# Keys and values of ctx projected one batch ahead of x in two attention stages

## The chip, the cores and the metric

The kernel runs on one core of a Trainium2 chip. The metric is the device time of one execution in microseconds, as the median of several runs. The engines of the core are TensorE (PE; its weight loads are PEld), VectorE (DVE), ScalarE (ACT), GpSimd (POOL) and SyncE (SP), which here issues most of the DMAs. They run side by side and meet at semaphores. Each executes its own instructions in order.

## The reference

Four layers, each an attention that reads `ctx` and a mixture of experts, on x of 8 batches x 512 tokens x 256 features in float32. The change touches the attentions of layer 1 (causal, no biases) and layer 3 (with biases), both with 16 heads of 16:

```python
x = x + jnp.tanh(g_xattn[1]) * _L1_xattn_ref(_layernorm(x, axis=-1), ctx_1024, ctx_1024, L1_xattn_wq, ...)
x = x + jnp.tanh(g_xattn[3]) * _L3_xattn_ref(_layernorm(x, axis=-1), ctx_1024, ctx_1024, L3_xattn_Wq, ...)

def _L3_xattn_ref(q, k, v, Wq, bq, Wk, bk, Wv, bv, Wo, bo):
    qh = proj(q, Wq, bq)
    kh = proj(k, Wk, bk)
    vh = proj(v, Wv, bv)
    scores = jnp.einsum('bhqd,bhkd->bhqk', qh, kh) / jnp.sqrt(jnp.float32(D_K))
```

The query comes from the normalised x. Key and value come from `ctx`, which is an input and does not change from layer to layer.

## The kernel before

Each layer is a stage of its own, and engines meet at the stage's ends. An attention stage has two parts, each a block at whose end all engines meet again: `projecting_heads`, which the change edits, and `attending`, which it does not.

`head_attention` is called three times: kind "self" (layer 0's feed-forward part), "causal" (layer 1) and "biased" (layer 3). In the trace's names all three are `a_...`. The projecting part of the causal one runs at 1335 to 1455 us, that of the biased one at 2902 to 3023 us.

A batch n is 512 tokens (NT = 4 tiles of 128), with 256 features in NC = 2 halves. Its steps:

- DVE computes statistics of x (`bn_stats`, L770): first the 4 tiles of batch 0, then the `mean_rstd` chain and `norm(0)`, then the 28 tiles of the other batches, again `mean_rstd`, and `norm(1)`. `norm(n)` (L733) writes xn in one of two buffers.
- PE: `turn_x(n)` transposes xn into pX (L598, 8 transposes), ACT copies it to xnT (`turned_x`, L668). `queries(n)` is 8 matmuls of 128x512 into pQ (L586), `keys(n)` 8 of 128x512 into pK (L586), `values(n)` 16 of 128x256 into pC, also called pV (L642). Keys and values read kvT, the transposed ctx, which was kept in DRAM in an earlier stage and is loaded into two buffers: batches 0 and 1 by SP at the stage's start (L545), the others by ACT (L710).
- q and k are stored as three bfloat16 parts. `first` (ACT, L682 with biases, L685 without) writes the first part from PSUM, `rest` (DVE, L749/L753) what is left in float32 and so frees pQ or pK, `second` (ACT, L690) the second part, `third` (DVE, L758) the third. SP stores the parts to DRAM (L550, 3 DMAs of 256 KB for q and 3 for k).
- Values: ACT copies pV into `a.V` (`turned_v`, L694) in the causal kind. In the biased kind DVE adds bv on the way (L814, 4 instructions), and also adds the output bias to x (L807, one per batch).
- For batches 1, 2 and 3 SP then waits for stores to land and issues `load_two_groups`, 14 DMAs (L478) that bring heads for `attending`.

The order on PE is turn_x(0), and then for each n: queries(n), keys(n), turn_x(n+1), values(n). ACT does first q, second k of n-1, second q, first k, turned_x(n+1), and the values' copy. DVE does norm(n+1), rest q, third k of n-1, the output bias, third q, rest k, the values with bv. `first(n, ...)` waits until the stores of batch n-2 have landed, for its parts lie in two buffers.

Of the kernel before, what the change touches and what calls it, by code (L numbers as in the profile page):

```python
# [6 lines left out]
ALU = mybir.AluOpType  # L7
# [122 lines left out]
def batch_of(t, i):  # L130

    return t[bass.ds(i, 1)].rearrange("o p c n -> (o p) c n")
# [351 lines left out]
def projecting_heads(nc, g, sem, a):  # L484
# [19 lines left out]
    with ExitStack() as ctx:  # L504
# [32 lines left out]
        with nc.Block() as block:  # L537
            @block.sync
            def _(sp):
                for dst, src in loads:  # L540
                    sp.dma_start(dst, src).then_inc(s.load, 16)

                if not self_attn:
                    for n in range(2):
                        sp.dma_start(kvT[:, n], batch_of(g.d_ctxT, n)).then_inc(came[n], 16)  # L545
                for n in range(B):
                    for name, parts, ready, order in (("q", qp, s.qd, Q_ORDER), ("k", kp, s.kd, K_ORDER)):
                        sp.wait_ge(ready, n + 1)
                        for m, r in enumerate(order):
                            sp.dma_start(a.d[name][n, :, m].rearrange("c p t -> p c t"), parts[:, n % 2, r]).then_inc(wrote[name][n % 2], 16)  # L550
                    if n in (1, 2):
                        sp.wait_ge(s.wq0 if n == 1 else s.wq1, NW)
                        sp.wait_ge(s.wk0 if n == 1 else s.wk1, NW)
                    if 0 < n <= RING // 2:
                        load_two_groups(sp, a, n - 1)
# [23 lines left out]
            def _(pe):  # L579
# [52 lines left out]
                def values(n):  # L632
# [10 lines left out]
                                                        start=c == 0, stop=c == NC - 1)  # L643
                    last.then_inc(s.v, 1)

                turn_x(0)
                for n in range(B):
                    if self_attn:
                        compressed(n)
                    queries(n)  # L650
                    if self_attn:
                        values(n)
                        if n + 1 < B:
                            turn_x(n + 1)
                    keys(n)
                    if not self_attn:
                        if n + 1 < B:
                            turn_x(n + 1)
                        values(n)

            @block.scalar
            def _(act):
                if biased:
                    act.wait_ge(s.load, 16 * len(loads))

                def turned_x(n):
                    act.wait_ge(s.xT, n + 1)
                    nc.scalar.copy(xnT[:], pX[:]).then_inc(s.xTc, 1)  # L668

                def first(n, p, done, wrote_by):  # L670

                    wait(act, wrote_by[n % 2], NW * (n // 2))
                    q = p is qp
                    if self_attn:
                        act.wait_ge(s.qf if q else s.kf, n + 1)
                        nc.scalar.copy(p[:, n % 2, 0], (qf if q else kf)[:]).then_inc(done, 1)
                        return
                    act.wait_ge(s.q if q else s.k, n + 1)
                    src = pQ if q else pK
                    if biased:  # L680
                        for c in range(NC):
                            last = nc.scalar.activation(p[:, n % 2, 0, c], src[:, c], ACT.Identity,  # L682
                                                        bias=(bq if q else bk)[:, c:c + 1])
                    else:
                        last = nc.scalar.copy(p[:, n % 2, 0], src[:])  # L685
                    last.then_inc(done, 1)

                def second(n, p, rest, ready, done):
                    act.wait_ge(ready, n + 1)
                    nc.scalar.copy(p[:, n % 2, 1], rest[:]).then_inc(done, 1)  # L690

                def turned_v(n):
                    act.wait_ge(s.v, n + 1)
                    nc.scalar.copy(a.V[:, n, :, :, 0:DH], pV.rearrange("p t (h d) -> p t h d", d=DH)).then_inc(s.vc, 1)  # L694

                act.wait_ge(s.const, 1)
                turned_x(0)
                for n in range(B):
                    if self_attn:
                        fill_rows(act, g, 0 if n < 6 else 2, 1024 * (n % 6), 1024)  # L700
                        act.wait_ge(s.cT, n + 1)
                        nc.scalar.copy(kvc[:], pC[:, 0]).then_inc(s.cTc, 1)
                        if n >= 1:
                            second(n - 1, kp, kf, s.kb, s.kc)
                        turned_v(n)
                        if n + 1 < B:
                            turned_x(n + 1)
                    if not self_attn and 0 < n < B - 1:
                        act.wait_ge(s.v, n)
                        act.dma_start(kvT[:, (n + 1) % 2], batch_of(g.d_ctxT, n + 1)).then_inc(came[(n + 1) % 2], 16)  # L710
                    first(n, qp, s.qa, wrote["q"])
                    if not self_attn:
                        if n >= 1:
                            second(n - 1, kp, kf, s.kb, s.kc)
                    second(n, qp, qf, s.qb, s.qc)
                    first(n, kp, s.ka, wrote["k"])
                    if not self_attn and n + 1 < B:
                        turned_x(n + 1)
                    if causal:
                        turned_v(n)  # L720
                second(B - 1, kp, kf, s.kb, s.kc)

            @block.vector
            def _(dve):
# [38 lines left out]
                def turned_by(f, src, table, ready, done, n):  # L763
                    dve.wait_ge(ready, n + 1)
                    nc.vector.tensor_tensor(f[:], src[:], table[:].unsqueeze(1).broadcast_to(wide), ALU.mult
                                            ).then_inc(done, 1)

                for lo, hi in ((0, NT), (NT, B * NT)):
                    for t in range(lo, hi):
                        last = nc.vector.bn_stats(a.w.stats[:, t, :], all_x[:, t, :])  # L770
# [1 line left out]
                    mean_rstd(nc, go, part_of(a.w, lo, hi))  # L772
                    if lo == 0:
                        norm(0)
                dve.wait_ge(s.load, 16 * len(loads))
                if not self_attn:
                    tgate = g.tg[:, 0, a.gate:a.gate + 1]
# [3 lines left out]
                for n in range(B):  # L781
# [17 lines left out]
                        rest(n, kp, s.ka, s.kb)  # L799
                        continue  # L800
                    rest(n, qp, s.qa, s.qb)
                    if n >= 1:
                        third(n - 1, kp, s.kc, s.kd)
                    if biased:
                        dve.wait_ge(s.xn, min(n + 2, B))
                        x = batch(g.x, n)
                        nc.vector.tensor_tensor(x, x, bo[:].unsqueeze(1).broadcast_to([P, NT, D]), ALU.add  # L807
                                                ).then_inc(s.scaled, 1)
                    third(n, qp, s.qc, s.qd)
                    rest(n, kp, s.ka, s.kb)  # L810
                    if biased:
                        dve.wait_ge(s.v, n + 1)
                        for t in range(NT):
                            last = nc.vector.tensor_tensor(a.V[:, n, t, :, 0:DH],  # L814
                                                           pV[:, t].rearrange("p (h d) -> p h d", d=DH),
                                                           bv[:].rearrange("p (h d) -> p h d", d=DH), ALU.add)
                        last.then_inc(s.vc, 1)
                third(B - 1, kp, s.kc, s.kd)


def attending(nc, g, sem, a):
# [2255 lines left out]
```

## Time and profile before

| | us |
|---|---|
| median of 3 runs | 3913.43 (3910.79 to 3918.06) |
| the profiled execution | 3908.63 |
| its span, first to last instruction | 3906.9 |
| mean granted clock of PE in it | 0.916 of full |
| projecting part, causal | 1335.5 to 1455.3 |
| projecting part, biased | 2902.4 to 3022.8 |

All times below are microseconds from the span's start. A granted clock of 1.00 is 2.4 GHz, 0.50 is 1.2 GHz. The projecting parts of the two stages are some 6% of the span together.

### The profile page before, as it was taken

The numbers are of one execution on the slowest core, as the hardware profiler recorded it, in microseconds if no ns is written. First come the engines' busy times: TensorE is split into PE (matmuls) and PEld (weight loads), VectorE is DVE, ScalarE is ACT, GpSimd is POOL, SyncE is SP. The second block draws the span as 40 slices with busy tenths as digits, with TensorE's granted clock in tenths as the row PEclk, the third lists the DMA queues.
The fourth block names the chain that finished last, engine by engine and source line by source line (L and its number), as shares of the span: only waits on it lengthen the run. The fifth ranks groups of instructions, "written<-read, shape, count | busy, mean of one in ns | idle before, by whom it ended". The sixth has DMA issues, their size and how long they took to land. (4 is left out here: it accounts for less than half of the span.)

```text
span 3906.9 us, 60337 instructions
## 1 busy us (share of the span) xinstructions
PE 3308.5 (85%) x21162; PEld 2128.5 (54%) x21162; DVE 2293.1 (59%) x5445; ACT 1494.9 (38%) x2154; POOL 799.8 (20%) x1085
## 2 busy tenths in 40 slices
PE   5698999799999499997599478779978999957993
PEld 5542333488888355665366244368855333336883
DVE  5889888331324657774411477745257988846234
ACT  0145777322233046663121122213414677713441
POOL 0100000011313300000366000014340000026636
PEclk9898999899999799997699799879989999968997
DMA  6173333113246172331544200023537222126776
GB/s 221 49 228 102 104 105 83 74 60 135 97 141 235 46 210 62 73 84 60 148 90 65 57 11 11 6 92 129 164 102 210 51 63 62 42 99 196 231 206 197
DMA packets 280703, 429.84 MB, mean 110 GB/s; under 512 B 45606, under 2 KB 204518, under 8 KB 279014
## 3 DMA queue, kind: packets, MB, share of 16 engines
q1 hardware_dynamic: 174806, 246.75, 22.1%
q0 software_dynamic: 38912, 92.32, 8.4%
q10 hardware_dynamic: 66704, 87.05, 6.4%
q8 instruction: 173, 2.83, 0.3%
q14 instruction: 108, 0.88, 0.1%
HBM read 239.21 MB, written 185.60 MB: 109 GB/s over the span
## 5 line engine op out<-in xcount | busy, mean ns | idle before, releaser
L1123 DVE TENSOR_REDUCE a_nm<-a_pR 128x1 f32<-128x512 f32 (+3 forms) x1536 | 869.9, 618 | 98.3 <-PE a_pR L952 50.4
L1074 ACT ACTIVATE a_P<-a_pST 128x1024 f32<-128x1024 f32 (+3 forms) x768 | 692.6, 916 | 329.9 <-PE a_pST L979 205.6
L952 PE MATMUL a_pR<-a_kl,a_ql 64*128 64x512 bf16 (+3 forms) x1536 | 545.5, 371 | 28.3 <-PEq L537 19.9
L973 PE MATMUL a_pST<-a_ql,a_kl 64*128 64x512 bf16 (+3 forms) x1536 | 425.1, 358 | 1.7 <-ACT a_P L1074 1.3
L979 PE MATMUL a_pST<-a_qr,a_kr 35*128 35x512 bf16 (+3 forms) x1536 | 419.0, 355 | 0.0
L952 PEld LDWEIGHTS a_pR<-a_kl,a_ql 64*128 64x128 bf16 x1536 | 144.4, 94 | 432.6 <-DVE a_nm L1123 245.2
L1020 PE MATMUL a_pO<-a_P,a_V 128*17 128x512 f32 (+3 forms) x3072 | 363.5, 545 | 1.4 <-ACT a_P L1074 1.3
L918 POOL CAST a_mm<-a_nm 128x16 bf16<-128x16 f32 x96 | 20.2, 211 | 1349.1 <-issue 942.9
L2662 PE MATMUL m0s_pY<-m0s_W,m0s_hT 128*128 x768 | 177.2, 385 | 0.2 <-issue 0.2
L979 PEld LDWEIGHTS a_pST<-a_qr,a_kr 35*128 35x128 bf16 x1536 | 142.5, 96 | 57.9 <-issue 1.8
L2121 PE MATMUL m3s_pH<-m3s_W,m3s_xTs 128*128 x704 | 172.1, 388 | 2.0 <-issue 1.9
L1782 DVE TENSOR_SCALAR m1e_y<-m1e_pY,m_gain 128x256 f32<-128x256 f32 x64 | 31.0, 484 | 225.0 <-PE m1e_pY L1744 225.0
L2662 PEld LDWEIGHTS m0s_pY<-m0s_W,m0s_hT 128*128 128x128 f32 x768 | 145.3, 194 | 18.6 <-issue 0.4
L2041 POOL DMA_INDIRECT m3s_yg<-expert_y,m3s_slot x128 | 123.5, 965 | 112.6 <-DMA expert_y<-m3s_ysb 54.5
L2032 POOL DMA_INDIRECT expert_rows<-m3s_xn,m3s_slot x128 | 124.2, 971 | 90.6 <-DVE m3s_slot L1869 52.3
L2121 PEld LDWEIGHTS m3s_pH<-m3s_W,m3s_xTs 128*128 128x128 f32 x704 | 127.9, 194 | 20.5 <-issue 5.5
L2704 ACT ACTIVATE m0s_sg<-m0s_pH 128x256 f32<-128x256 f32 x128 | 48.6, 383 | 220.3 <-PE m0s_pH L2635 220.2
L2635 PE MATMUL m0s_pH<-m0s_W,m0s_xT 128*128 128x256 f32 x512 | 121.4, 398 | 4.3 <-DVE x_all L2801 4.3
L973 PEld LDWEIGHTS a_pST<-a_ql,a_kl 64*128 64x128 bf16 x1536 | 107.1, 94 | 32.8 <-ACT a_P L1074 16.5
L2556 POOL DMA_INDIRECT m0s_yg<-expert_y,m0s_slot x64 | 62.8, 981 | 301.0 <-DMA expert_y<-m0s_ysb 205.3
L2335 DVE TENSOR_TENSOR m3s_h<-m3s_pH,m3s_sg 128x256 f32<-128x256 f32 x88 | 37.1, 423 | 147.3 <-ACT m3s_sg L2219 146.2
L2635 PE MATMUL m0s_pH<-m0s_xT,m0s_Wsi 128*128 128x256 f32 x512 | 117.5, 388 | 4.3 <-DVE m0s_hT L2801 4.3
(542 smaller groups left out, 6716.5 us busy)
## 6 DMA issues: line engine op xcount, KB each, us to landing
a_ql<-a_dq SPq DMA_DIRECT2D x192, 128.0 KB, 3.1
m0s_rows<-expert_rows SPq DMA_DIRECT2D x48, 512.0 KB, 4.1
m3s_rows<-expert_rows SPq DMA_DIRECT2D x88, 256.0 KB, 3.4
expert_y<-m3s_ysb ACTq DMA_DIRECT2D x88, 256.0 KB, 3.6
a_dq<-a_qp SPq DMA_DIRECT2D x72, 256.0 KB, 4.5
a_dk<-a_kp SPq DMA_DIRECT2D x72, 256.0 KB, 2.8
a_kl<-a_dk SPq DMA_DIRECT2D x96, 128.0 KB, 3.3
a_kl<-a_dk SPq DMA_DIRECT2D x192, 64.0 KB, 3.2
```

What stands on the lines that cost most here:

```text
L952: last = nc.tensor.matmul(o[:, 0:keys], a.ql[own_rows(j), slot, j // 2, t * P:(t + 1) * P], a.kl[own_rows(j), slot, j // 2, 0:keys], start ...
L973: nc.tensor.matmul(pST[:, pair, j, lo:S], a.kl[own_rows(j), n % RING, pair, kt * P:(kt + 1) * P], a.ql[own_rows(j), n % RING, pair, lo:S], ...
L979: return nc.tensor.matmul(pST[:, pair, j, lo:S], a.kr[own_rows(j, KM), n % RING, pair, kt * P:(kt + 1) * P], a.qr[own_rows(j, KM), n % RIN ...
L1020: last = nc.tensor.matmul(pO[32 * j:32 * j + VW, lo:S], a.V[:, b, kt, 4 * hg + j, :], Pb[:, k % 2, j, lo:S], start=kt == 0, stop=kt == NT - 1)
L1074: nc.scalar.activation(Pb[:, k % 2, 2 * pair:2 * pair + 2, lo:S], pST[:, pair, :, lo:S], ACT.Exp, scale=float(DH) ** -0.5).then_inc(s.exp, 1)
L1123: nc.vector.tensor_reduce(nm[:, step % 2, t, j:j + 1], bank(unit)[:, 0:keys], AX.X, ALU.max, negate=True).then_inc(s.used_dve, 1)
L2032: nc.gpsimd.indirect_dma_start(used_rows(g.d_rows, p), bass.IndirectOffsetOnAxis(ap=slots.slot[:, j, i:i + 1], axis=0), xn[:, i, :], None) ...
L2041: nc.gpsimd.indirect_dma_start(yg[:, n % GRING], None, used_rows(g.d_y, p), bass.IndirectOffsetOnAxis(ap=slots.slot[:, j, i:i + 1], axis=0 ...
L2121: last = nc.tensor.matmul(pH[:, u % 2, t], xTs[:, n % RX, c, t * P:(t + 1) * P], w1, start=c == 0, stop=c == NC - 1)
L2556: nc.gpsimd.indirect_dma_start(yg[:, n % GRING], None, d_y[p], bass.IndirectOffsetOnAxis(ap=slots.slot[:, j, i:i + 1], axis=0)).then_inc(s ...
L2635: last = nc.tensor.matmul(pH[:, n % 2, k], left, right, start=c == 0, stop=c == NC - 1)
L2662: last = nc.tensor.matmul(pY[:, y % 2, t], hT[:, y % RH, f, t * P:(t + 1) * P], w2, start=f == 0, stop=f == FC - 1)
```

## The change

In the two kinds that attend to ctx, keys(0) and values(0) are projected before x of batch 0 is turned, and in the loop keys and values of n+1 follow turn_x(n+1) during batch n. ACT's and DVE's orders, the loads of kvT and SP's order of stores (k before q) follow suit. DVE takes the rest of k(0), and in the biased kind the values of batch 0, between norm(0) and the 28 statistics. The self kind keeps its order.

```diff
@@ SP
-                    for name, parts, ready, order in (("q", qp, s.qd, Q_ORDER), ("k", kp, s.kd, K_ORDER)):
+                    both = (("q", qp, s.qd, Q_ORDER), ("k", kp, s.kd, K_ORDER))
+                    for name, parts, ready, order in both if self_attn else both[::-1]:
@@ PE
+                if not self_attn:
+                    keys(0)
+                    values(0)
                 turn_x(0)
...
-                    keys(n)
-                    if not self_attn:
-                        if n + 1 < B:
-                            turn_x(n + 1)
-                        values(n)
+                        keys(n)
+                    elif n + 1 < B:
+                        turn_x(n + 1)
+                        keys(n + 1)
+                        values(n + 1)
@@ ACT
+                else:
+                    first(0, kp, s.ka, wrote["k"])
                     if causal:
-                        turned_v(n)
-                second(B - 1, kp, kf, s.kb, s.kc)
+                        turned_v(0)
+                    turned_x(0)
+                    for n in range(B):
+                        if n + 2 < B:
+                            act.wait_ge(s.v, n + 1)
+                            act.dma_start(kvT[:, n % 2], batch_of(g.d_ctxT, n + 2)).then_inc(came[n % 2], 16)
+                        first(n, qp, s.qa, wrote["q"])
+                        second(n, kp, kf, s.kb, s.kc)
+                        second(n, qp, qf, s.qb, s.qc)
+                        if n + 1 < B:
+                            turned_x(n + 1)
+                            first(n + 1, kp, s.ka, wrote["k"])
+                            if causal:
+                                turned_v(n + 1)
@@ DVE
                     if lo == 0:
                         norm(0)
+                        if not self_attn:
+                            dve.wait_ge(s.load, 16 * len(loads))
+                            rest(0, kp, s.ka, s.kb)
+                            if biased:
+                                shifted_v(0)
...
                     rest(n, qp, s.qa, s.qb)
-                    if n >= 1:
-                        third(n - 1, kp, s.kc, s.kd)
+                    third(n, kp, s.kc, s.kd)
...
                     third(n, qp, s.qc, s.qd)
-                    rest(n, kp, s.ka, s.kb)
...
+                    if n + 1 < B:
+                        rest(n + 1, kp, s.ka, s.kb)
+                        if biased:
+                            shifted_v(n + 1)
+                if self_attn:
+                    third(B - 1, kp, s.kc, s.kd)
```

`shifted_v(n)` holds the wait for values(n) and the 4 additions of bv that stood in the loop before.

## Rows read from the trace of the kernel before

**Rows 1.** The page's first part: busy time of each engine and its share.

```profile
PE 3308.5 (85%) x21162; PEld 2128.5 (54%) x21162; DVE 2293.1 (59%) x5445; ACT 1494.9 (38%) x2154; POOL 799.8 (20%) x1085
```

**Rows 2.** Windows: stretch, length, busy of PE, PEld, DVE, ACT, POOL, clock, DMA.

```profile
1351.80:1358.60 6.80, 5.57 (x13) 3.12 (x14) 6.80 (x22) 1.01 (x1) 0.00 (x0) 0.50 0.00 0
1364.00:1367.05 3.05, 0.00 (x1) 0.00 (x1) 2.84 (x11) 0.00 (x0) 0.00 (x0) 1.00 0.00 0
1378.30:1389.50 11.20, 11.20 (x42) 6.92 (x41) 5.93 (x9) 5.89 (x7) 0.00 (x0) 1.00 0.57 189
1455.30:1474.50 19.20, 17.67 (x153) 10.44 (x155) 16.02 (x39) 5.08 (x6) 1.73 (x8) 0.50 0.08 27
2205.60:2208.40 2.80, 2.78 (x10) 2.26 (x11) 1.23 (x1) 0.71 (x1) 0.00 (x0) 0.50 0.03 6
2918.10:2925.20 7.10, 5.87 (x13) 3.42 (x14) 7.10 (x23) 1.01 (x1) 0.00 (x0) 0.50 0.01 2
```

**Rows 3.** Timeline, causal stage's head: start, length, engine, line, operation, [idle before <-releaser].

```profile
1351.64 9.23 DVE L770 BATCH_NORM_STATS2 a_stats<-x_all 128x6 f32<-128x256 f32 x28
...
1354.97 5.56 PE L586 MATMUL a_pQ<-a_xnT,a_Wq 128*128 128x512 f32 x8 [1.16 <-ACT a_xnT L668]
...
1360.37 3.60 PE L586 MATMUL a_pK<-a_kvT,a_Wk 128*128 128x512 f32 x8
...
1365.62 1.38 DVE L733 TENSOR_SCALAR a_xn<-x_all,a_mean,a_rstd 128x256 f32<-128x256 f32 x4
1366.91 1.22 DVE L753 TENSOR_TENSOR a_qf<-a_pQ,a_qp 128x1024 f32<-128x1024 f32 x1
...
1367.05 1.09 PE L598 MATMUL a_pX<-ident,a_xn 128*128 128x128 f32 x8 [3.09 <-DVE a_xn L733]
```

**Rows 4.** Timeline, biased stage's head: kvT's load, the statistics, later evacuations by DVE.

```profile
2906.21 0.94 SPq L545 DMA_DIRECT2D a_kvT<-ctx_turned  x2
...
2917.92 9.24 DVE L770 BATCH_NORM_STATS2 a_stats<-x_all 128x6 f32<-128x256 f32 x28
...
2937.26 1.41 DVE L749 SCALAR_TENSOR_TENSOR a_kf<-a_pK,a_bk,a_kp 128x512 f32<-128x512 f32 x2
...
2938.58 1.41 DVE L814 TENSOR_TENSOR a_V<-a_pC,a_bv 128x256 f32<-128x256 f32 x4
```

**Rows 5.** DMA issues at 2906.1 to 2906.5: count, KB, us from issue to landing.

```profile
a_kvT<-ctx_turned SPq DMA_DIRECT2D x1, 512.0 KB, 6.1
```

**Rows 6.** Timeline of PE, layer 2's attention, as it starts after a long pause.

```profile
2205.62 1.97 PE L1283 MATMUL t_pA<-ident,t_xn 128*128 128x128 f32 x8 [23.86 <-DVE t_xn L1432]
2207.38 4.24 PE L1273 MATMUL t_pB<-t_kvT,t_wT 128*128 128x512 f32 x8
```

**Rows 7.** Waits in the causal, then the biased stage: total, times, longest.

```profile
ACT a_qp L685 <- DMA a_dq<-a_qp: 5.7, 1, 5.7
```

```profile
ACT a_qp L682 <- DMA a_dq<-a_qp: 7.1, 1, 7.1
```

**Rows 8.** Timeline, the two ends: last projections and the start of attending.

```profile
1439.60 3.70 PE L586 MATMUL a_pQ<-a_xnT,a_Wq 128*128 128x512 f32 x8 [0.82 <-ACT a_xnT L668]
...
1446.57 3.62 PE L642 MATMUL a_pC<-a_Wv,a_kvT 128*128 128x256 f32 x16
...
1446.77 1.23 DVE L758 TENSOR_TENSOR a_qp<-a_qf,a_qp 128x1024 bf16<-128x1024 f32 x1
...
1455.33 0.30 PE L952 MATMUL a_pR<-a_kl,a_ql 64*128 64x128 bf16 x2 [5.14 <-PEq L537]
...
3007.25 3.70 PE L586 MATMUL a_pQ<-a_xnT,a_Wq 128*128 128x512 f32 x8 [1.51 <-ACT a_xnT L668]
...
3014.22 3.62 PE L642 MATMUL a_pC<-a_Wv,a_kvT 128*128 128x256 f32 x16
...
3017.18 1.44 SPq L550 DMA_DIRECT2D a_dq<-a_qp  x3
...
3022.82 1.01 PE L952 MATMUL a_pR<-a_kl,a_ql 64*128 64x512 bf16 x3 [4.99 <-PEq L537]
```

More of the change, by code:

```diff
@@ L696, in _ @@
                 act.wait_ge(s.const, 1)
-                turned_x(0)
-                for n in range(B):
-                    if self_attn:
+                if self_attn:
+                    turned_x(0)
+                    for n in range(B):
                         fill_rows(act, g, 0 if n < 6 else 2, 1024 * (n % 6), 1024)
@@ L707, in _ @@
                             turned_x(n + 1)
[L708 to L712, printed above, removed]
-                        if n >= 1:
[L714 to L718, printed above, removed]
-                    if causal:
-                        turned_v(n)
-                second(B - 1, kp, kf, s.kb, s.kc)
+                        first(n, qp, s.qa, wrote["q"])
+                        second(n, qp, qf, s.qb, s.qc)
+                        first(n, kp, s.ka, wrote["k"])
+                    second(B - 1, kp, kf, s.kb, s.kc)
+                else:
+                    first(0, kp, s.ka, wrote["k"])
+                    if causal:
+                        turned_v(0)
+                    turned_x(0)
+                    for n in range(B):
+                        if n + 2 < B:
+                            act.wait_ge(s.v, n + 1)
+                            act.dma_start(kvT[:, n % 2], batch_of(g.d_ctxT, n + 2)).then_inc(came[n % 2], 16)
+                        first(n, qp, s.qa, wrote["q"])
+                        second(n, kp, kf, s.kb, s.kc)
+                        second(n, qp, qf, s.qb, s.qc)
+                        if n + 1 < B:
[3 more added lines that the diff above has]
+                                turned_v(n + 1)
             @block.vector
@@ L766, in turned_by, with shifted_v @@
                                             ).then_inc(done, 1)
+                def shifted_v(n):
+                    dve.wait_ge(s.v, n + 1)
+                    for t in range(NT):
+                        last = nc.vector.tensor_tensor(a.V[:, n, t, :, 0:DH],
+                                                       pV[:, t].rearrange("p (h d) -> p h d", d=DH),
+                                                       bv[:].rearrange("p (h d) -> p h d", d=DH), ALU.add)
+                    last.then_inc(s.vc, 1)
                 for lo, hi in ((0, NT), (NT, B * NT)):
@@ L801, in _ @@
                     rest(n, qp, s.qa, s.qb)
-                    if n >= 1:
-                        third(n - 1, kp, s.kc, s.kd)
+                    third(n, kp, s.kc, s.kd)
                     if biased:
@@ L809, in _ @@
                     third(n, qp, s.qc, s.qd)
-                    rest(n, kp, s.ka, s.kb)
[L811 to L818, printed above, removed]
+                    if n + 1 < B:
+                        rest(n + 1, kp, s.ka, s.kb)
+                        if biased:
+                            shifted_v(n + 1)
+                if self_attn:
+                    third(B - 1, kp, s.kc, s.kd)
 def attending(nc, g, sem, a):
```

## The prediction

> **What bounds the kernel now.** I read the page first: PE is busy for 85% of the span [rows 1], but that is an average over stages, and the change lies in two parts of 120 us each. So I went to the windows of those parts, then to the timelines of their heads and ends, then to the waits.
>
> In the steady part PE is full. A batch is turn_x, keys, queries and values; the window of one whole batch shows PE busy for 11.20 of 11.20 us [rows 2]. The 8 transposes take 1.09, of which the last 0.2 overlap what follows [rows 3], so a projection takes (11.20 - 0.9) / 3 = 3.43 us at the clock's high level. The order of the steps within a period changes nothing in their sum.
>
> In the head it is DVE that is late. Before, PE does turn_x(0), queries(0), keys(0) and then stands idle for 3.05 us until norm(1) gives it xn of batch 1 [rows 2, 3]. Norm(1) stands behind the 28 statistics of 9.23 us and the rstd chain, all on DVE without a gap from 1351.64 to 1365.62 [rows 3]. From 1367.05 on PE runs nearly without a pause. That is the point to hold the change against: **work taken out of the time before xn(1) gains nothing, for PE already waits there.**
>
> **The change part by part.**
>
> *PE's total after xn(1).* Before, between xn(1) and the last projection plus the values come turn_x 1 to 7, queries and keys 1 to 7, and values 0 to 7. After, values(0) has gone ahead: one projection less, 3.43 us per stage. But the stage's end moves too (next item), so it is counted with the tail.
>
> *Tail.* Before, values(7) is PE's last work: in the causal stage from 1446.57 for 3.62 us, so to 1450.19, and attending starts at 1455.33, 5.14 later, as the second and third part of k(7) are queued behind the copy of V on ACT [rows 8]. In the biased stage 3017.84 to 3022.82 is 4.98, with the third part of k(7) behind the values' additions on DVE. After, queries(7) is last, and behind it come first, rest, third of k, (output bias), third of q, three stores. The same chain stands in the trace of before. Causal: queries(7) ends at 1443.30, the third part of q is written from 1446.77 for 1.23; SP is then just through with k's stores, issues q's in 1.44 from 1448.3, and 0.4 later attending could start: 1450.1, so 6.8 after PE's last work. Biased: queries(7) ends at 3010.95, the stores of q are issued from 3017.18 for 1.44, plus 0.4: 3019.0, so 8.1 [rows 8]. Sum: causal -3.43 + 6.8 - 5.14 = -1.8; biased -3.43 + 8.1 - 4.98 = -0.3.
>
> *DVE before xn(1), causal.* Between norm(0) and the statistics now stands rest(0, k), one instruction of 1.22 [rows 3]. Keys(0) needs kvT, which in the biased stage is there 10 us after the stage's start (2906.21 + 6.1 against 2902.4 [rows 4, 5]); by that, 1345.5 at the latest, and with four loads fewer ahead of it I take 1343.5. Keys(0) is then done near 1349 to 1351, ACT's first takes 1.0, and norm(0) ends at 1351.6: no wait, or some 0.4 at the bound. Behind this instruction are queued the statistics, the rstd chain, norm(1), and PE's whole steady part: +1.2. If keys(0) were 2 us later, DVE would wait, and each us would count in full.
>
> *DVE before xn(1), biased.* Two steps: rest(0, k) of 1.41 and the values with bv of 1.41 [rows 4], and both wait for PE. kvT is issued at 2906.21 and lands 6.1 later [rows 4, 5]: PE starts at 2912.4. PE comes from a long pause, at 0.50. Work that takes t at 1.00 takes t + L/2, where L is how long the clock stays low. Rows for L: 2.8 where PE went on without a pause after its transposes (2205.6), 6.8 and 7.1 where it paused 1.2 for ACT's copy [rows 2, 3, 6]. Keys(0) and values(0) have no pause between, so I take 4.4, nearer to the first row. Values(0) ends at 2912.4 + 6.86 + 2.2 = 2921.5, DVE is through with it at 2923.1 (0.2 of semaphores), and the statistics, which started at 2917.92, start 5.2 later. Bounds: L of 2.8 gives 4.4, L of 7.1 gives 6.6.
>
> *The clock at xn(1).* Before, PE's idle time there is 3.05 us and the clock stays at 1.00 [rows 2]. After, keys(0) is no longer between queries(0) and xn(1). In the causal stage queries(0) ends near 1359, xn(1) comes at 1368.3: 9 us idle. In the biased stage it is 2928 to 2939: 11 us. The pause of 5.14 at 1450 brought PE back at 0.50 [rows 2, 8], so these will. The restart costs L/2, and it is on the path: everything behind it is PE's own work. Bounds 1.4 and 3.5; with L = 4.4 it is 2.2 per stage. The transposes and the first 8 matmuls of the row at 2205.6 take 5.84 against 4.30 at the high level, 1.5 [rows 6].
>
> The Trainium skill speaks against this change at this point: "TensorE: Matmul & The Clock Gate", in the section "HAM oscillation — how this bites in real kernels", says that idle time between bursts puts the array back to the low clock, and charges half of the time at that level. The trace agrees with both halves: 5.14 us idle came back at 0.50, and 2.8 us at 0.50 cost 1.5. Were the clock held through the gap, the sum would be 4.4 less.
>
> *The wait for stores.* Before, ACT's first(6, q) waited for the stores of q(4): 5.7 and 7.1 us [rows 7], of which 0.82 and 1.51 reached PE as idle time [rows 8]. After, third(n, k) comes in iteration n of DVE's loop, not n+1, and the loads for attending follow the stores of the same batch: stores and loads leave earlier against PE's order, by most of a batch less the 3.43 that queries(n) itself is later, some 5 us. But k(4) is now wanted by first(6, k) only some 12 us after its issue. In the causal stage DVE has time to spare (5.93 busy of 11.20 [rows 2]): -0.8. In the biased one the values' 1.41 plus norm's 1.38 must fit into the 3.43 of queries, which leaves 0.6 [rows 3, 4]: -1.2, bounds -1.5 and +2.5.
>
> *At nothing:* PE's turn_x(0) behind values(0), ACT's V copy ahead of turned_x(0) (1.0) and queries(0) late by 2 us: hidden by 9 us of idle PE; without DVE's statistics in the way they would cost 2. DVE's wait for loads ahead of the statistics: the loads are issued before kvT, and even kvT is there at 2912.3, 5.6 before 2917.9. Two kvT loads on ACT's queue are issued a batch earlier and wanted more than 10 us later. SP's k before q: both are issued within the period of 11.2. Attending starts at 0.50 before and after; it runs there for 19 us [rows 2], bounds 0 either way.
>
> **Sum.** Causal: 1.2 + 2.2 - 1.8 - 0.8 = +0.8. Biased: 5.2 + 2.2 - 0.3 - 1.2 = +5.9. Together +6.7 on the profiled execution of 3908.6, which was 4.8 below the median of the runs; on the median of 3913.4 it is 3920.1.
>
> **The rivals.**
> 1. *A new wait in the biased stage (slower).* The store of k lands late, ACT stands at first(n+1, k), and DVE's chain of rest, values and norm(n+2) reaches PE's turn_x. For: a wait of 7.1 us for a store exists, and only 0.6 is spare. Against: stores start earlier. It decides from 0.6 us of lateness; 2.5 at one batch and the lost gain of 1.2, with L of 5.5 instead of 4.4 (+1.6), give 6.7 + 5.3 = +12, 3925.4.
> 2. *The clock and PE's head are harmless.* Keys(0) and values(0) are through before DVE comes to them, and the gap leaves the clock high: biased DVE +2.8, restart 0, all of the old wait gone: 1.2 - 1.8 - 0.8 + 2.8 - 0.3 - 1.5 = -0.4, 3913.0. Against it: kvT's landing and the 5.14 row.
> 3. *It does what its words say:* PE's 6.86 us per stage come off because PE, not DVE, bounds the head. Then two times 6.86 less, 3900. Against it: 3.05 us idle at xn(1), released by DVE.
>
> **How the numbers follow.** Chances: the forecast 0.60, rival 1 0.22, rival 2 0.13, rival 3 0.05. A measurement can tell 0.2%, 7.8 us, from no change. The forecast's own bounds are L of 2.8 (+4.3) and 7.1 with no gain from the stores (+13): a third of its chance lies above 7.8. So slower is 0.20 + 0.20 = 0.40, faster 0.05 and a little for run to run spread, 0.07, and same 0.53. The range goes from rival 2 less a little spread, 3912, to 3928, the upper bound of 3926.5 and a little.
>
> **What would show it.** Right: PE idle for 9 to 11 us before the first turn_x(1), clock 0.50 after it; the biased stage's 28 statistics start near 2923 relative to a stage start of 2902.4; the parts 1335.5 to 1455.3 and 2902.4 to 3022.8 longer by about 1 and 6 us; no long wait of first(6, q). Wrong: the two parts shorter; statistics in the biased stage later by only 3; idle time of PE at turn_x in the middle of the biased stage.

## The result and the profile after

The changed kernel takes 3922.06 us (median of 20 runs, 3918.17 to 3927.43), the one before 3911.22 (20 runs beside them): a ratio of 1.0027 with a 95% interval of 1.0020 to 1.0034. It is slower by 10.8 us, where 6.7 were predicted. The profiled execution took 3918.17 us with a span of 3916.4, against a span of 3906.9 before: +9.5.

How much of that lies in the two edited parts? I measure each from its first statistics to the first matmul of attending, the same two points as in the prediction. Causal: 119.8 us before, 120.6 after. Biased: 120.3 before, 126.4 after. Together +6.9. So about 4 us of the 10.8 lie in stages that no edit touches, and that became the question of the experiments.

First the edited parts. The timeline of the causal head after (start, length, engine, line, operation, idle before and its releaser; in this trace the stage begins 0.36 us later than in the one before, to be taken off):

```profile
1343.47 6.24 PE L587 MATMUL a_pK<-a_kvT,a_Wk 128*128 128x512 f32 x8 [36.33 <-DMA a_kvT<-ctx_turned]
...
1352.00 1.22 DVE L764 TENSOR_TENSOR a_kf<-a_pK,a_kp 128x1024 f32<-128x1024 f32 x1
...
1353.14 9.24 DVE L789 BATCH_NORM_STATS2 a_stats<-x_all 128x6 f32<-128x256 f32 x28
...
1355.18 3.70 PE L587 MATMUL a_pQ<-a_xnT,a_Wq 128*128 128x512 f32 x8 [1.14 <-ACT a_xnT L672]
...
1368.54 1.97 PE L599 MATMUL a_pX<-ident,a_xn 128*128 128x128 f32 x8 [9.66 <-DVE a_xn L744]
...
1370.30 4.71 PE L587 MATMUL a_pK<-a_kvT,a_Wk 128*128 128x512 f32 x8
...
1374.85 3.62 PE L643 MATMUL a_pC<-a_Wv,a_kvT 128*128 128x256 f32 x16
```

The two lines of DVE are the whole argument of the first step: keys(0) is done in time, the evacuation of keys stands between norm(0) and the statistics without a wait, and it pushes them from 1351.64 [rows 3] to 1353.14, 1.1 us after the shift of the stage is taken off. Then PE is idle for 9.66 us where it was idle for 3.09, and comes back with transposes of 1.97 instead of 1.09 [rows 3]. The windows show the level (stretch, length, busy of PE, PEld, DVE, ACT, POOL, clock, DMA):

```profile
1357.90:1368.50 10.60, 0.98 (x3) 0.15 (x1) 9.94 (x41) 1.96 (x2) 0.00 (x0) 0.71 0.00 0
1368.50:1371.80 3.30, 3.26 (x10) 2.44 (x11) 3.30 (x3) 1.96 (x2) 0.00 (x0) 0.50 0.03 11
1378.30:1389.50 11.20, 11.20 (x42) 6.91 (x40) 6.02 (x9) 5.94 (x6) 0.00 (x0) 1.00 0.43 146
```

PE does its work after the gap at 0.50, the 1.2 GHz level, at first; a period later it is as full as before [rows 2].

The biased head after (the stage begins 6.40 us later than before):

```profile
2918.78 5.36 PE L587 MATMUL a_pK<-a_kvT,a_Wk 128*128 128x512 f32 x8 [21.39 <-DMA a_kvT<-ctx_turned]
...
2925.65 1.41 DVE L760 SCALAR_TENSOR_TENSOR a_kf<-a_pK,a_bk,a_kp 128x512 f32<-128x512 f32 x2 [1.24 <-ACT a_kp L686]
...
2927.63 1.42 DVE L782 TENSOR_TENSOR a_V<-a_pC,a_bv 128x256 f32<-128x256 f32 x4 [0.57 <-PE a_pC L643]
...
2928.97 9.23 DVE L789 BATCH_NORM_STATS2 a_stats<-x_all 128x6 f32<-128x256 f32 x28
...
2944.75 1.97 PE L599 MATMUL a_pX<-ident,a_xn 128*128 128x128 f32 x8 [11.48 <-DVE a_xn L744]
2946.51 5.08 PE L587 MATMUL a_pK<-a_kvT,a_Wk 128*128 128x512 f32 x8
2951.43 3.62 PE L643 MATMUL a_pC<-a_Wv,a_kvT 128*128 128x256 f32 x16
```

Here DVE does wait, twice, 1.24 and 0.57 us, for the chain from the load of ctx over PE and ACT, and the statistics start 4.65 later than in [rows 4]. Near the end of the same stage stands something the causal one doesn't have:

```profile
3010.35 1.27 ACT L686 ACTIVATE a_kp<-a_pK,a_bk 128x512 bf16<-128x512 f32 x2 [2.29 <-DMA a_dk<-a_kp]
3010.86 3.60 PE L587 MATMUL a_pQ<-a_xnT,a_Wq 128*128 128x512 f32 x8
...
3015.73 1.09 PE L599 MATMUL a_pX<-ident,a_xn 128*128 128x128 f32 x8 [1.27 <-DVE a_xn L744]
```

ACT waits for a store of keys, DVE's chain behind it reaches the next xn late, and PE stands for 1.27 us. And the two ends, last projection to first matmul of attending:

```profile
1445.48 3.60 PE L587 MATMUL a_pQ<-a_xnT,a_Wq 128*128 128x512 f32 x8
...
1454.05 1.99 SPq L551 DMA_DIRECT2D a_dq<-a_qp  x3
...
1456.49 0.30 PE L972 MATMUL a_pR<-a_kl,a_ql 64*128 64x128 bf16 x2 [7.42 <-PEq L537]
```

```profile
3035.27 1.01 PE L972 MATMUL a_pR<-a_kl,a_ql 64*128 64x512 bf16 x3 [8.13 <-PEq L537]
```

### The profile page after: what moved, and what is told of

Same layout as the page of the kernel before. It is cut to its first block and busy times, and to the rows that moved or that the text cites. A ratio compares the mean times of both kernels' runs of the same rounds, so it can differ in the third digit from the quotient of the medians.

```text
span 3916.4 us, 60339 instructions
## 1 busy us (share of the span) xinstructions
PE 3315.8 (85%) x21162; PEld 2129.8 (54%) x21162; DVE 2293.4 (59%) x5445; ACT 1495.5 (38%) x2154; POOL 799.4 (20%) x1085
## 5 line engine op out<-in xcount | busy, mean ns | idle before, releaser
L2061 POOL DMA_INDIRECT m3s_yg<-expert_y,m3s_slot x128 | 123.1, 962 | 108.9 <-DMA expert_y<-m3s_ysb 54.3
```

Of the source, the lines that this page charges most:

```text
L2061: nc.gpsimd.indirect_dma_start(yg[:, n % GRING], None, used_rows(g.d_y, p), bass.IndirectOffsetOnAxis(ap=slots.slot[:, j, i:i + 1], axis=0 ...
```

## The experiments

All kernels were timed beside the kernel before; those of one group of runs share its runs. "Part" is a stage from its first statistics to attending, read from the profiled execution; the kernel before itself showed 119.8 and 119.2 (causal), 120.3 and 121.5 (biased) in its two profiles, so a single part is good to about 1 us. Each kernel has one profile. The ratio is estimated from all runs and can differ a little from the quotient of the two medians.

| kernel | median, us | before, us | ratio (95%) | causal part | biased part |
|---|---|---|---|---|---|
| after | 3922.06 | 3911.22 | 1.0027 (1.0020 to 1.0034) | 120.6 | 126.4 |
| only_causal | 3919.62 | 3911.35 | 1.0021 (1.0012 to 1.0030) | 121.2 | 120.6 |
| only_biased | 3917.08 | 3911.35 | 1.0013 (1.0004 to 1.0022) | 118.8 | 124.4 |
| evac_late | 3913.61 | 3911.35 | 1.0003 (0.9994 to 1.0012) | 119.9 | 121.5 |
| held_clock | 3931.80 | 3911.35 | 1.0047 (1.0034 to 1.0061) | 125.1 | 132.2 |
| held_clock_short | 3918.74 | 3911.53 | 1.0020 (1.0011 to 1.0029) | 118.6 | 123.1 |
| late_and_held | 3909.55 | 3911.53 | 0.9994 (0.9985 to 1.0003) | 117.9 | 121.4 |
| gap_filled | 3910.04 | 3911.53 | 0.9997 (0.9987 to 1.0006) | 116.0 | 117.8 |
| before_again | 3911.64 | 3911.53 | 1.0001 (0.9992 to 1.0010) | 119.2 | 121.5 |
| before_plus_4 | 3921.10 | 3911.97 | 1.0021 (1.0012 to 1.0030) | 121.8 | 123.4 |
| before_plus_8 | 3919.12 | 3911.97 | 1.0022 (1.0012 to 1.0031) | 121.9 | 125.6 |
| before_plus_12 | 3923.94 | 3911.97 | 1.0032 (1.0022 to 1.0042) | 126.0 | 123.0 |
| q_stored_first | 3932.55 | 3911.97 | 1.0051 (1.0039 to 1.0063) | 122.8 | 131.8 |

before_again is the kernel before under another name, a control.

**One stage at a time.** The kernel has the old and the new `projecting_heads`, and one of the two stages gets the old one.

```
-        projecting_heads(nc, g, sem, a)
+        (projecting_heads if kind == "causal" else projecting_heads_before)(nc, g, sem, a)
```

> The change in the causal stage alone; the biased stage runs the code of before. My theory (the cost is where the two projecting parts are): the causal part grows by 0.8 us in the profile and the whole by 0.8, so 0.0 to +0.1% against before. Rival (something outside the projecting parts, such as the attending part or later stages, pays for the change): the part grows by 0.8 but the whole by 3 or more.

> The change in the biased stage alone; the causal stage runs the code of before. My theory: the biased part grows by 6.0 us and the whole by about 6, +0.15%, and the two halves add up to what the full change costs. Rival (the missing 4 us between the 6.9 us that the two parts grew by and the 10.8 us of the medians lie outside of the parts): the whole grows by 9 or more here.

The parts come out near where they should: with the causal edit alone 121.2 and 120.6, with the biased edit alone 118.8 and 124.4 (2 us under the changed kernel's 126.4, as PE's idle time of 1.27 us near the stage's end isn't there). The totals don't. The causal edit alone, with a part that is 1 to 2 us longer, costs 8.3 us (at least 4.7 by its interval); the biased one, with a part 3 to 4 us longer, costs 5.7. That the two add up to 14.0 where both together cost 10.8 is within the noise of the intervals. That 1 to 2 us in the causal part cost at least 4.7 is not: the untouched stages were slower too.

**The evacuation out of the way of the statistics.** Batch 0's keys (and, biased, its values) are taken from PSUM behind norm(1) instead of ahead of the statistics; PE's order stays the changed one.

```
                     if lo == 0:
                         norm(0)
-                        if not self_attn:
-                            dve.wait_ge(s.load, 16 * len(loads))
-                            rest(0, kp, s.ka, s.kb)
-                            if biased:
-                                shifted_v(0)
...
                 for n in range(B):
                     if n + 1 < B:
                         norm(n + 1)
...
+                    if n == 0:
+                        rest(0, kp, s.ka, s.kb)
+                        if biased:
+                            shifted_v(0)
                     rest(n, qp, s.qa, s.qb)
```

> The changed kernel with one thing moved: DVE takes rest of k(0), and in the biased kind the values of batch 0, after norm(1) instead of before the 28 statistics. Theory: PE's turn_x(1) comes 1.1 us earlier in the causal and 4.6 us earlier in the biased stage, nothing else moves, so 5.7 us less than the changed kernel, about +4 to +5 against before. Rival (DVE is not what holds xn(1), PE or ACT is): turn_x(1) starts where it did, no gain. Second rival (the evacuations come back as a wait of keys(1) or values(1) behind turn_x(1)): the gain is under 3 us.

From the stage's start, turn_x(1) comes 1.1 us earlier in the causal and 4.6 us earlier in the biased stage, as expected. The biased part falls from 126.4 to 121.5, the causal one from 120.6 to 119.9, and the time is 2.3 us above the runs of before beside it, within its interval of no change, where the changed kernel is 10.8 above its own (+4 to +5 was expected, the interval ends at +4.7). What is left in its heads is the idle PE and its restart (timelines of evac_late, both stages):

```profile
1368.22 1.97 PE L599 MATMUL a_pX<-ident,a_xn 128*128 128x128 f32 x8 [8.55 <-DVE a_xn L744]
1369.98 5.20 PE L587 MATMUL a_pK<-a_kvT,a_Wk 128*128 128x512 f32 x8
...
2937.84 1.97 PE L599 MATMUL a_pX<-ident,a_xn 128*128 128x128 f32 x8 [7.21 <-DVE a_xn L744]
2939.61 5.45 PE L587 MATMUL a_pK<-a_kvT,a_Wk 128*128 128x512 f32 x8
```

The step "DVE before xn(1)" is thereby shown: where the evacuation stands decides 4.6 us of the biased head.

**The clock held through the gap.** The changed kernel, and in the gap ahead of turn_x(1) PE runs matmuls into pX whose results are overwritten: 20 and 24 calls, and, since these overran the gap, 10 and 12. (One such call of 128x512 f32 stands as two rows of 0.43 us.)

```
                     elif n + 1 < B:
+                        if n == 0:
+                            for i in range(10 if causal else 12):
+                                nc.tensor.matmul(pX[:, i % NC, :], Wq[:, 0, 0, :], xnT[:, 0, :], start=True, stop=True)
                         turn_x(n + 1)
```

> The changed kernel with 20 (causal) and 24 (biased) idle matmuls of 128x512 into pX between queries(0) and turn_x(1), so that PE does not stand still there; their result is overwritten. Theory: the clock is 1.00 when turn_x(1) starts, and from turn_x(1) to values(1) it takes 4.3 us instead of 6.3 and 6.7, so 2.0 + 2.4 = 4.4 us less than the changed kernel. Rival (the clock costs nothing on the path, as DVE or ACT set the pace after xn(1)): clock 1.00 but the parts are as long as before this edit.

> As held_clock with 10 and 12 matmuls instead of 20 and 24: in the trace one matmul of 128x512 in float32 is two rows of 0.43 us, so held_clock ran for 17 and 21 us and covered xn(1) by 8 and 9 us; it lost 10 us more instead of gaining. Here the fill takes 8.6 and 10.4 us and ends before xn(1). Theory: turn_x(1) to values(1) takes 4.3 us in both stages instead of 6.3 and 6.7, so some 4.4 us less than the changed kernel. Rival (the clock costs nothing on the path): the parts stay at 120.6 and 126.4.

The first of the two was badly sized: its matmuls ran for 17.33 us from 1358.65, xn(1) was ready 7 us before they ended (9 in the biased stage), and the parts grew by 4.5 and 5.8. It doesn't price the restart. The second fits the gap. Windows of its fill and of the work after it, causal, then biased:

```profile
1358.20:1367.00 8.80, 8.72 (x21) 3.59 (x19) 8.14 (x36) 1.96 (x2) 0.00 (x0) 1.00 0.00 0
1367.70:1375.60 7.90, 7.84 (x33) 5.52 (x34) 5.70 (x9) 2.97 (x3) 0.00 (x0) 1.00 0.59 197
2932.50:2943.00 10.50, 10.45 (x25) 4.36 (x23) 9.81 (x40) 2.20 (x3) 0.00 (x0) 1.00 0.00 0
2944.10:2952.00 7.90, 7.86 (x33) 5.54 (x34) 6.12 (x7) 3.22 (x4) 0.00 (x0) 1.00 0.58 197
```

The clock stays at 1.00, and from turn_x(1) to the next queries 7.82 us pass in both stages, where the changed kernel took 9.76 and 10.13: 1.9 and 2.3 us less. The parts are 2.0 and 3.3 shorter; the last 1.1 of the 3.3 is PE's idle time ahead of turn_x(7), 0.17 us here instead of 1.27. So the restart costs what the prediction put on it, and it is on the path. Of the 5.3 us 3.6 arrive by the medians (+7.2 over the runs of before beside it, instead of +10.8), a difference that the intervals don't resolve. In the trace, layer 1's experts lose 3.5 us (see below).

**Both remedies**, the two edits above together:

> evac_late and held_clock_short together (the gap is shorter by 1.1 and 4.6 us, so in the biased stage the fill covers xn(1) by some 3 us; I leave the count for a clean comparison). Theory, parts as the rows of the two edits add: causal 120.6 - 1.1 - 2.0 = 117.5, biased 126.4 - 4.7 - 2.4 + 3 = 122.3. Rival (the two are one cost counted twice): less than 3 us under the better of the two in the causal part.

The parts are 117.9 and 121.4 (in the biased stage the fill overran xn(1) by 3.0 us, as expected, so some 3 of the 121.4 are the fill's own). The total is 3909.55: 2.0 us under the runs of before beside it, an interval that includes no change, and so the whole 10.8 of the changed kernel are gone.

**The gap filled with work.** Rather than empty matmuls, keys(1) and values(1) run in the gap, ahead of turn_x(1), and DVE evacuates batch 0 in the middle of its statistics.

```
+                    elif n == 0:
+                        keys(1)
+                        values(1)
+                        turn_x(1)
                     elif n + 1 < B:
                         turn_x(n + 1)
                         keys(n + 1)
                         values(n + 1)
...
                     for t in range(lo, hi):
+                        if t == NT + 15 and not self_attn:
+                            dve.wait_ge(s.load, 16 * len(loads))
+                            rest(0, kp, s.ka, s.kb)
+                            if biased:
+                                shifted_v(0)
                         last = nc.vector.bn_stats(a.w.stats[:, t, :], all_x[:, t, :])
```

(ACT's and DVE's loops follow that order.)

> The changed kernel carried on: keys(1) and values(1) are projected in the gap between queries(0) and xn(1), ACT takes their first part before second of q(0), DVE takes batch 0's evacuations in the middle of the 28 statistics and norm one batch earlier. Theory (DVE's statistics bound the head, and only work in PE's idle gap comes free): the 6.9 us of two projections leave the path and the clock stays up; per stage -6.9 - 2.2 + 1.2 for ACT's copy, that is -7.9 against the changed kernel in the causal stage and -9.5 in the biased one, some 6 to 7 us under the kernel before. Rival (DVE, now with two batches' evacuations behind norm(1), holds turn_x(2) or keys(3)): the gain per stage is under 4 us.

The parts are 116.0 and 117.8, the shortest of all, 3.8 and 2.6 us under the kernel before's. The expectation was 6 to 7 us under before in all. The total is 3910.04, 1.5 below before with an interval that includes no change. One part of that expectation failed in both stages: the clock was to stay up. PE still stands for 2.20 and 2.89 us at turn_x(1), and the work behind it runs at the low level (windows, causal, then biased):

```profile
1371.30:1378.10 6.80, 5.48 (x8) 2.19 (x7) 6.27 (x10) 2.06 (x2) 0.00 (x0) 0.50 0.62 209
2941.40:2948.20 6.80, 5.58 (x13) 3.12 (x14) 6.70 (x15) 1.96 (x2) 0.00 (x0) 0.50 0.43 141
```

This is the direction in which the change could win, but no run here shows a gain in the total.

**A pure delay.** Three kernels leave the kernel before as it is, and DVE repeats the statistics of the causal stage's first four tiles once, twice or three times ahead of norm(0). Nothing is moved and PE's work is the same; the program is longer by these instructions.

```
                     if lo == 0:
+                        for i in range(1 if causal else 0):
+                            for t in range(lo, hi):
+                                last = nc.vector.bn_stats(a.w.stats[:, t, :], all_x[:, t, :])
+                            go(last)
                         norm(0)
```

> The kernel before with a pure delay of known size, nothing moved: in the causal stage's head VectorE repeats the statistics of the first batch's four tiles once, just ahead of the first normalized x (1.41 us for the four in the trace of before, and some 0.1 for the wait). Every engine of that stage waits for that x, so the causal part grows by about 1.5 us. If a small edit costs what it adds, the kernel's time is +1.5 us (3913.0 beside 3911.5). If the stages behind it start at another phase of the clock's low stretches and TensorE loses or wins a stretch of about 3 us in one of them (the theory for the part of the change's cost that lies in no edited stage), the parts nobody touched differ by about 3 us in one or two places and the time is anywhere from -2 to +6, with the edited part at +1.5 all the same.

> As the run with one repeat, but the four statistics are repeated twice: about +3.0 us in the causal part. One to one: +3.0 us in all (3914.5 beside 3911.5). With the clock's phase carried into the stages behind: not on a line with the runs of one and of three repeats, but at a step, -1 to +7.

> As the run with one repeat, but repeated three times: about +4.5 us in the causal part. One to one: +4.5 us in all (3916.0 beside 3911.5), the three runs on one line of slope 1. With the clock's phase carried on: the three totals are not on that line, and each one's difference to it is found in untouched stages whose low-clock stretches have another length.

One repeat is one row of 1.40 us in the trace of before_plus_4. The totals are +9.1, +7.2 and +12.0 us. The lower ends of the three intervals, +4.7, +4.7 and +8.6, are above the 1.5, 3.0 and 4.5 that were added: **a delay of 1.4 us in one place makes this kernel at least 4.7 us slower.** By the medians two of the three lie above what was expected even with the clock in it (-2 to +6 for one repeat, -1 to +7 for two). The causal parts grew by 2.0, 2.1 and 6.2. The biased parts, whose code is untouched, grew by 3.1, 5.3 and 2.7 over the first profile (1.1 less over the second), and their timeline says how for some 3 us of it. First the kernel before, then before_plus_8: the windows of the end of keys(0), of PE's idle time ahead of turn_x(1), and of what follows.

```profile
2925.50:2930.48 4.98, 4.97 (x12) 1.91 (x10) 4.50 (x23) 1.26 (x2) 0.00 (x0) 1.00 0.00 0
2930.48:2933.72 3.24, 0.01 (x1) 0.01 (x1) 3.02 (x11) 0.00 (x0) 0.00 (x0) 1.00 0.00 0
2933.72:2938.18 4.46, 4.46 (x25) 3.79 (x25) 4.46 (x6) 3.11 (x4) 0.00 (x0) 1.00 0.00 0
```

```profile
2938.00:2942.74 4.74, 4.74 (x11) 1.76 (x10) 4.22 (x23) 1.26 (x2) 0.00 (x0) 1.00 0.00 0
2942.74:2944.80 2.06, 0.00 (x0) 0.00 (x0) 1.88 (x7) 0.00 (x0) 0.00 (x0) 1.00 0.00 0
2944.90:2951.60 6.70, 5.88 (x18) 5.08 (x19) 5.76 (x9) 3.11 (x4) 0.00 (x0) 0.50 0.20 68
```

```profile
2945.72 1.97 PE L598 MATMUL a_pX<-ident,a_xn 128*128 128x128 f32 x8 [2.98 <-DVE a_xn L733]
2947.48 5.68 PE L642 MATMUL a_pC<-a_Wv,a_kvT 128*128 128x256 f32 x16
```

The same code has the same gap, 3.24 us in one and 2.98 in the other. In the first the clock stays at 1.00 and values(0) takes 3.62; in the second the clock falls to 0.50 before the gap is over and the transposes and values take 1.97 and 5.68. The length of the gap doesn't decide it. In the heads that run the old code, gaps ahead of turn_x(1) of 2.92 to 3.27 us kept the clock in seven cases (both stages of both profiles of the kernel before, one each in only_causal, only_biased and before_plus_8), and gaps of 2.27, 2.96, 2.96, 2.98 and 3.54 us lost it, all five in delayed kernels. What decides it isn't shown. The stages between show the same, in PE's busy time for the same instructions. Layer 2's attention, then its experts up to the biased stage: the kernel before, before_again, the changed kernel, before_plus_4 (columns as above).

```profile
2178.27:2562.08 383.81, 270.63 (x848) 151.71 (x849) 276.51 (x662) 76.43 (x117) 2.06 (x9) 0.87 0.05 16
2562.08:2902.49 340.41, 313.61 (x1638) 277.45 (x1638) 141.65 (x498) 106.43 (x188) 124.21 (x129) 0.93 0.41 128
```

```profile
2180.44:2567.50 387.06, 274.03 (x848) 152.94 (x849) 276.54 (x662) 76.38 (x117) 2.06 (x9) 0.87 0.05 16
2567.50:2907.90 340.40, 313.65 (x1638) 277.29 (x1638) 141.54 (x497) 106.45 (x188) 124.25 (x129) 0.93 0.41 129
```

```profile
2178.64:2565.39 386.75, 273.19 (x848) 152.71 (x849) 276.48 (x662) 76.33 (x117) 2.06 (x9) 0.87 0.05 16
2565.39:2908.89 343.50, 316.93 (x1638) 280.28 (x1638) 141.48 (x498) 106.43 (x188) 124.34 (x129) 0.92 0.41 127
```

```profile
2180.96:2568.45 387.49, 274.62 (x849) 153.06 (x849) 276.37 (x662) 76.50 (x117) 2.07 (x9) 0.87 0.05 16
2568.45:2911.95 343.50, 316.95 (x1638) 280.29 (x1638) 141.48 (x497) 106.58 (x188) 124.31 (x129) 0.92 0.41 127
```

DVE's, ACT's and POOL's busy times agree to 0.2 us or so. PE's for the experts is 313.6 or 316.9 and nothing between, with the clock at 0.93 or 0.92, and the stage is 340.4 or 343.5 long. It was 340.4 in both profiles of the kernel before, in evac_late, late_and_held (340.5) and only_biased; 343.5 in the changed kernel, both held_clock kernels, gap_filled, q_stored_first and all three delayed ones; and 337.3 in only_causal. Those are steps of 3.1 us, and the trace shows what the longer of the two stages has more. In the same place, right behind the same idle time of 1.35 us (ahead of a transpose into m2s_pT, at 2672.76 in the kernel before and at 2674.37 in the changed one), the clock of the changed kernel falls for 10.24 us of full work. The kernel before, then the changed kernel:

```profile
2674.82:2685.06 10.24, 10.24 (x67) 9.33 (x67) 1.68 (x5) 4.62 (x8) 7.81 (x9) 1.00 0.36 127
```

```profile
2676.43:2686.67 10.24, 10.24 (x42) 9.41 (x42) 0.00 (x0) 2.11 (x4) 7.80 (x9) 0.50 0.30 104
```

Both times PE is busy all the time, with 67 instructions at 1.00 and 42 at 0.50. Every kernel with 343.5 has this low stretch, and none with 340.4 or 337.3 has it.

Layer 2's attention varies in a similar way, but between two profiles of the kernel before, too (383.8 and 387.1), so what it adds can't be put on an edit. Layer 1's experts (from their first transposes to the first matmul of layer 2's attention) are a third such place: 352.7 and 352.8 in the kernel before and 352.7 in the changed one, but 354.6, 354.3 and 355.9 in the delayed kernels, and 356.8, 356.2 and 356.0 in held_clock, held_clock_short and late_and_held.

The Trainium skill ("TensorE: Matmul & The Clock Gate", section "What's actually happening") says that the number of matmuls that run cold differs between runs of one kernel, by the gate's own phase when the work starts. The traces fit that, between two kernels and in the middle of them: 3.62 or 5.68 us for the same values(0) after nearly the same gap. That the gate's phase is the reason is what the Trainium skill says; no run here tests it. The same section calls the cost of the ramp under 1% of a typical kernel. The restarts of the two edited heads, 2.0 and 2.4 us of 3907, are 0.11%, so that holds for them, but the whole change was of that order.

**SyncE's old order of stores.** The changed kernel with q's stores ahead of k's in each batch.

```
-                    for name, parts, ready, order in both if self_attn else both[::-1]:
+                    for name, parts, ready, order in both:
```

> The changed kernel with SyncE's stores in the old order, q ahead of k in each batch, and nothing else different. The theory (rival 1 of the prediction in part): what is left of slack ahead of the first cast of keys is small, so keys stored some 2 to 4 us later delay the cast of batch n+2: waits of ScalarE for the k stores of 2 to 5 us in the biased part in batches 4 to 6 (the changed kernel had one of 2.3), and the biased part 2 to 5 us longer than the changed kernel's 126.4; the causal part, where the waits were 0.3, 0 to 2 longer. In all 3922 to 3930. If the order doesn't matter: waits as before, 3920 to 3922.

The biased part grows by 5.4 us and the causal one by 2.2, each just over the end of what was expected. Rows of the biased stage of q_stored_first, waits for the stores first (total, times, longest), then its timeline:

```profile
ACT a_kp L686 <- DMA a_dk<-a_kp: 8.6, 3, 4.0
```

```profile
3008.30 0.69 ACT L686 ACTIVATE a_kp<-a_pK,a_bk 128x512 bf16<-128x512 f32 x1 [3.99 <-DMA a_dk<-a_kp]
...
3013.68 1.09 PE L599 MATMUL a_pX<-ident,a_xn 128*128 128x128 f32 x8 [2.97 <-DVE a_xn L744]
3014.61 5.30 PE L587 MATMUL a_pK<-a_kvT,a_Wk 128*128 128x512 f32 x8
...
3048.12 1.01 PE L972 MATMUL a_pR<-a_kl,a_ql 64*128 64x512 bf16 x3 [10.14 <-PEq L537]
```

The wait for the store of keys grows from 2.29 to 3.99, PE's idle time from 1.27 to 2.97 (+1.7). After it keys(6) takes 5.30 instead of 3.60 at the falling clock (+1.7), and the tail is 10.14 instead of 8.13 (+2.0), as keys are now stored last. That is all of the 5.4. So the change's reversal of the stores is a necessary part of it, and rival 1's mechanism, the late store of keys, is real and close: 1.7 us more of it doubled its price by way of the clock.

## Why the prediction came out as it did

The forecast of 3920.1 lies 2.0 us under the measured 3922.06, inside the range, and 0.27% slower lies above the bound of 0.2% that the text set (its chance for that was 0.40, for no change 0.53). The likeliest case, with its mechanism, was the right one; as a sum it was short: +6.7 where +10.8 came. That only 2.0 are missing in the time itself is luck: the forecast stands on a median of before that was 2.2 above that of the 20 runs.

| step | predicted | measured |
|---|---|---|
| causal, DVE before xn(1) | +1.2 | +1.1 |
| causal, restart of PE at the low clock | +2.2 | +2.0 |
| causal, tail | -1.8 | -1.3 |
| causal, wait for stores | -0.8 | -1.0 |
| biased, DVE before xn(1) | +5.2 | +4.6 |
| biased, restart | +2.2 | +2.4 |
| biased, tail | -0.3 | -0.5 |
| biased, wait for stores | -1.2 | -0.4 |
| both parts | +6.7 | +6.9 |
| stages that no edit touches | 0 | +2.6 in the profiles, about +4 by the medians |

The measured column compares the first profile of the kernel before with the changed kernel. Against before_again the biased part grew by 4.9 us and not by 6.1, as the old wait for stores cost PE 2.75 us of idle time there instead of 1.51; the row "biased, wait for stores" would then be about -1.6. So that row is known to about 1 us only.

*Where the working was right.* PE waited for DVE at xn(1), so work taken from ahead of that point gained nothing and DVE's added work counted in full (evac_late). The idle time of 9.66 and 11.48 us is the "9 to 11" of the text, the clock after it is 0.50, and the price of the restart was confirmed by taking it away (held_clock_short). The restart is measured against 7.76 us for turn_x, keys and values at the high level: 9.76 and 10.13 pass until the next queries.

*Sizes that were off.* The causal tail: SP's three stores of q took 1.99 and not the 1.44 of [rows 8], which gave 7.42 instead of 6.8. The biased head: the load of ctx landed as predicted (9.9 us after the stage's start), keys(0) and values(0) took 8.8 against 9.06, and DVE lost 4.65. The biased stores: the old loss of the last periods (1.9, of which 1.51 is the idle time in [rows 8]) was gained back, and 1.5 of it came again as the new wait for keys. The text gave rival 1 this wait at 2.5 us for one batch; it was there at 1.27 of idle PE. It also comes near one of the text's own signs of being wrong, PE idle at a turn_x: it was the last one, turn_x(7). So the forecast and rival 1 both held in part. The wait varies: it leaves PE 0.17 us idle in held_clock_short and nothing in only_biased.

*The step that failed* is one the sum didn't have: every stage behind an edit was costed at nothing. The delayed kernels refute that: 1.4 us in one place cost at least 4.7 in all. Of the changed kernel's +9.5 in the profiles, +3.1 are the step in layer 2's experts, a stretch at the low clock that the kernel before doesn't have; layer 2's attention (+2.9) and the last experts (-3.4) also moved, and as before_again moved by +3.3 and -3.1 in the same two, these are run to run. The control has the favourable step in the experts, so the +3.1 is the part that I put down to the edits. That is likely, not shown: the step came in all three delayed kernels and in neither profile of the kernel before, but that is five profiles, one execution each, and each of these kernels is also a program of another length. What is shown, by the medians, is that a delay alone makes the kernel slower by more than itself. What decides the step isn't settled: evac_late and late_and_held enter that stage 0.8 and 3.9 us later than the changed kernel and have the short one, gap_filled enters it 1.3 earlier and has the long one. The parts and that step are 6.9 + 3.1 = 10.0, close to the 10.8 of the medians, but the profiles differ by 9.5 and from the control's by 5.5, so the agreement proves little: one profile each can't say where the 4 us between the parts and the medians lie.

*Rivals 2 and 3.* Rival 2 (head and clock harmless) is refuted by the 1.24 and 0.57 us of DVE's waits and by the 0.50 after the gap. late_and_held comes near its two conditions (DVE's statistics wait for nothing, the clock is 1.00 at turn_x(1)), and its time is 2.0 under the runs of before beside it, where the rival said 0.4 under. Rival 3 needed PE to be the bound in the head; it isn't, as PE stands for 9.66 and 11.48 us waiting for DVE's xn(1).

## What to carry to other kernels

Before work is moved ahead of a wait, ask which engine ends that wait: if it isn't the one that is relieved, the move gains nothing, and every instruction that it puts on the engine that does end the wait is paid in full. Taking matmuls out of a short gap's front makes a long gap, and its price is the restart behind it; put other matmuls in, don't leave it open, and look at the clock afterwards: in gap_filled 2.20 us of idle time were left and the clock still fell. And in a kernel whose PE has idle gaps of about 3 us, changes of under 0.3% need not add up: time a pure delay of the same size beside the change before the difference is put down to what the change does.

## What was unexpected of the hardware

- One gap, one code, two outcomes: after 3.24 us of idle PE values(0) took 3.62, after 2.98 us in a delayed kernel 5.68. The prediction had read the 3.05 of [rows 2] as a length that is safe.
- 1.4 us of added statistics cost 9.1 us by the medians (at least 4.7), and 2.9 us cost no more (7.2).
- A stage of 1638 matmuls whose code and inputs don't change takes 337.3, 340.4 or 343.5 us in 14 profiles, with nothing between, and PE's busy time moves in the same steps. The last of these steps is 10.24 us of full work at a clock of 0.50 behind an idle time of 1.35 us, the same idle time after which the clock stayed at 1.00 in the kernel before.
- An empty stretch filled with 10 or 12 matmuls whose results nobody reads made the work behind it 1.9 and 2.3 us shorter.
